# Zero rows that fill the operands of score and bias matmuls to 32 rows

**Profiler page.** The page is one execution under the profiler, slowest core; times in us unless marked ns, Lnnn a source line. Parts: engine busy times, 40 slices in busy tenths (PEclk is TensorE's granted clock), DMA queues, the critical chain, the costliest instruction groups (busy, mean ns, idle before and its releaser), DMA issues. The chain is left out here.

```text
span 3023.0 us, 33038 instructions
## 1 busy us (share of the span) xinstructions
PE 2394.2 (79%) x10689; PEld 1464.0 (48%) x10692; DVE 1312.3 (43%) x3615; ACT 862.3 (29%) x1893; POOL 241.3 (8%) x363
## 2 busy tenths in 40 slices
PE   2897888802498997878628879999989996899987
PEld 0333555501266774444414535655756664544444
DVE  2003666498655624555453544554222223244421
ACT  0001333231433412434433125454112223123311
POOL 0000000041100001111101000000011111100000
PEclk9998555555599998898868678898989998866568
DMA  3211000011000001000001010000011100000000
GB/s 109 51 52 22 2 1 1 1 37 40 18 11 21 0 1 51 14 17 11 16 13 42 1 32 11 10 10 0 0 38 32 31 16 9 17 1 1 1 1 14
DMA packets 99441, 57.13 MB, mean 19 GB/s; under 512 B 64826, under 2 KB 94345, under 8 KB 99018
## 3 DMA queue, kind: packets, MB, share of 16 engines
q1 hardware_dynamic: 83954, 51.71, 6.2%
q10 hardware_dynamic: 15384, 4.13, 0.7%
HBM read 51.95 MB, written 2.82 MB: 18 GB/s over the span
## 5 line engine op out<-in xcount | busy, mean ns | idle before, releaser
L226 PE MATMUL banks<-work 128*128 128x256 f32 (+3 forms) x1040 | 332.5, 457 | 75.6 <-POOL work L2574 37.7
L226 PEld LDWEIGHTS banks<-work 128*128 128x128 f32 (+2 forms) x1040 | 210.6, 238 | 134.0 <-issue 80.8
L304 PE MATMUL banks<-probs_T,work 128*128 128x256 f32 (+1 forms) x768 | 201.3, 388 | 11.3 <-DVE work L340 11.2
L285 PE MATMUL banks<-ident,probs 128*128 128x128 f32 x972 | 184.6, 318 | 19.6 <-DVE probs L597 13.3
L3149 PE MATMUL banks<-weights_even,x_T 128*128 128x384 f32 x512 | 177.2, 491 | 10.0 <-PEq L3065 10.0
L427 POOL TENSOR_SCALAR norm_rstd<-norm_moments 128x1 f32<-128x1 f32 x96 | 24.4, 254 | 1998.8 <-DVE norm_moments L416 1998.5
L285 PEld LDWEIGHTS banks<-ident,probs 128*128 128x128 f32 x972 | 140.6, 172 | 66.9 <-DVE probs L273 21.8
L256 ACT ACTIVATE probs<-masked_scores,neg_max 128x256 f32<-128x256 f32 (+1 forms) x264 | 131.4, 498 | 145.8 <-DVE neg_max L243 145.2
L294 ACT ACTIVATE probs_T<-banks 128x512 f32<-128x512 f32 (+1 forms) x260 | 144.2, 555 | 59.0 <-PE banks L285 58.9
L436 ACT ACTIVATE x_T<-banks 128x256 f32<-128x256 f32 x96 | 36.8, 384 | 411.0 <-PE banks L393 409.6
L304 PEld LDWEIGHTS banks<-probs_T,work 128*128 128x128 f32 (+1 forms) x768 | 120.1, 173 | 64.6 <-issue 35.4
(11 more groups left out here) (422 smaller groups left out, 4052.0 us busy)
## 6 DMA issues: line engine op xcount, KB each, us to landing
work<-input_pieces SPq DMA_DIRECT2D x144, 48.0 KB
weights_even<-in_L_ffn_w_gate SPq DMA_DIRECT2D x16, 192.0 KB, 2.6
weights_even<-in_L_ffn_w_up SPq DMA_DIRECT2D x16, 192.0 KB, 3.4
weights_even<-in_L_ffn_w_down SPq DMA_DIRECT2D x8, 384.0 KB, 4.5
weights_even<-in_L_ffn_w SPq DMA_DIRECT2D x2, 1024.0 KB
weights_odd<-in_L_attn_Wo SPq DMA_DIRECT2D x1, 2048.0 KB
weights_odd<-in_L_attn_Wq SPq DMA_DIRECT2D x8, 256.0 KB
weights_even<-in_L_xattn_W_o SPq DMA_DIRECT2D x8, 256.0 KB, 2.7
```

Of the source, the lines that this page charges most:

```text
L226: mm = pe.matmul(out[:, qt, 0:n], q[:, qt * P:(qt + 1) * P], k[:, 0:n], start=(i == 0), stop=(i == len(parts) - 1))
L285: mm = pe.transpose(self.turn_bank[u % 2][:, at:at + P], self.probs[:, u % self.PROBS, qt, kt * P:(kt + 1) * P], self.ident[:, :])
L304: mm = pe.matmul(self.value_bank[u % 2][rows, 0:S], w, self.probs_T[:, u % 3, kt * S:(kt + 1) * S], start=(kt == 0), stop=(kt == QT - 1))
```

**Starting point.**

| | before |
|---|---|
| median of three runs | 3036.0 us (3017.9 to 3040.5) |
| profiled execution | 3024.76 us, span 3023.0 us |
| TensorE matmul busy | 2394.2 us (79%) |
| TensorE weight load busy | 1464.0 us (48%) |
| VectorE busy | 1312.3 us (43%) |
| ScalarE busy | 862.3 us (29%) |
| mean granted clock of TensorE | 0.807 |

**Reference program.**

```python
# layer 0 attention: 16 heads of 16, causal, bias in every projection
# layer 2 attention: linear, 16 heads of 16
s = jnp.einsum('bhncd,bhnmd->bhncm', qc, kc)
intra = jnp.einsum('bhncm,bhnmd->bhncd', where(mask, s, 0.0), vc)
# layer 3 cross attention: 32 query heads, 8 key heads, head dimension 8
score = jnp.einsum('bhqd,bhkd->bhqk', qh, kh) / math.sqrt(HEAD_DIM)
attn = jax.nn.softmax(score, axis=-1)
out = jnp.einsum('bhqk,bhkd->bhqd', attn, vh)
return out.transpose(0, 2, 1, 3).reshape(N, S_, EMBED) @ Wfc.T + bfc
# layer 3 feed-forward: eight experts, two per token, and a shared one
down = jnp.einsum('td,ebd->teb', x, wd) + bd[None]
shared = _gelu(x @ ws_d.T + bs_d) @ ws_u.T + bs_u
```

**Patch.** Score matmuls of the first attention, the linear attention and the last cross attention read all 32 rows of a band. The bias rows of the first attention's and the last cross attention's output and of the last feed-forward part become tiles of 128 rows, zeroed by GpSimd, with the bias in row 0, and the bias matmul reads 128 rows of ones against them. The last feed-forward part thereby gets a block of its own that zeroes the tile before its weights are loaded. Nothing is copied into bands anew.

```diff
@@ linear_tail
-            pe.matmul(out, core.ones[0:1, :], bias, start=True, stop=False)
+            pe.matmul(out, core.ones[:, :], bias, start=True, stop=False)
@@ L0Attention, and the same in L3Cross
-        self.bo = a.take(D, rows=1)
+        self.bo = a.take(D)
...
     def zero_pads(self, pool):
...
+        pool.memset(self.bo, 0.0)
@@ L0Attention.run
-                        rows = slice(32 * r, 32 * r + self.HD)
+                        rows = slice(32 * r, 32 * r + 32)
@@ L3Cross.run, scores and scores_T
-                            rows = slice(32 * g, 32 * g + self.ROWS)
+                            rows = slice(32 * g, 32 * g + 32)
@@ L2Linear.run
-                            rows = slice(32 * (first_head + h), 32 * (first_head + h) + self.HD)
+                            rows = slice(32 * (first_head + h), 32 * (first_head + h) + 32)
@@ L3Ffn
-    PADDED = False
+    PADDED = True
 
     def zero_pads(self, pool):
-        pass
+        pool.memset(self.b_down, 0.0)
...
-        self.b_down = a.take(self.W + self.BOT, rows=1)
+        self.b_down = a.take(self.W + self.BOT)
...
-                        pe.matmul(out, core.ones[0:1, :], self.b_down[:, span], start=True, stop=False)
+                        pe.matmul(out, core.ones[:, :], self.b_down[:, span], start=True, stop=False)
```

More of the change, by code:

```diff
@@ L561, in load @@
         sp.dma_start(self.wo, dram["L0_attn_w_out"].rearrange("(c p) n -> p c n", p=P)).then_inc(sem, 16)
-        sp.dma_start(self.bo, dram["L0_attn_b_out"].rearrange("(a n) -> a n", a=1)).then_inc(sem, 16)
+        sp.dma_start(self.bo[0:1, :], dram["L0_attn_b_out"].rearrange("(a n) -> a n", a=1)).then_inc(sem, 16)
         self.group_load(core, sp, 0)
@@ L2074, in load @@
         get(self.wo, dram["L3_xattn_Wfc"].rearrange("(c p) n -> p c n", p=P))
-        get(self.bo, dram["L3_xattn_bfc"].rearrange("(a n) -> a n", a=1))
+        get(self.bo[0:1, :], dram["L3_xattn_bfc"].rearrange("(a n) -> a n", a=1))
     def step_at(self, h):
@@ L3488, in load @@
                          (self.ws_down, dram["L3_ffn_ws_d"].rearrange("(c p) n -> p c n", p=P)),
-                         (self.b_down[:, 0:self.W], dram["L3_ffn_bd"].rearrange("(a e) n -> a (e n)", a=1)),
-                         (self.b_down[:, self.W:], dram["L3_ffn_bs_d"].rearrange("(a n) -> a n", a=1)),
+                         (self.b_down[0:1, 0:self.W], dram["L3_ffn_bd"].rearrange("(a e) n -> a (e n)", a=1)),
+                         (self.b_down[0:1, self.W:], dram["L3_ffn_bs_d"].rearrange("(a n) -> a n", a=1)),
                          (self.w_up, dram["L3_ffn_wu"].rearrange("(c p) n -> p c n", p=P)),
```

**After the run.** Change in run time: -4.0%.

The kernel takes 2909.4 us (median of four runs, 2903.1 to 2911.3) against 3030.2 us before (four runs). The ratio is 0.9599, its 95% interval 0.9556 to 0.9642: 120.9 us less. TensorE is busy for less time, at a higher granted clock: 0.846 in the mean, 0.807 before.

What follows compares the result with a forecast made beforehand. TensorE at a lowered clock was taken to set the pace in the three attention stages; savings of 70, 17, 8 and 10 us summed to 105 off 3036, giving 2931 us, between 2855 and 3030.

Steps and rivals of the forecast that it cites:

- The main cause: Three attention stages: unfilled rows were read as the reason for TensorE's low clock, so filled rows would raise it.
- Busy is not enough: Three attention stages: TensorE is busy nearly throughout at clocks of 0.54 to 0.60, so being busy does not release the clock.
- Sizes of the two score stages: Last cross attention from 236 to 165 us, saving 70; linear attention from 56 to about 39 us, saving 17.
- the projection behind the last cross attention: Projection after the last cross attention, at clock 0.55: it would start faster, saving 8 us.
- 10 us for the first attention: First attention: VectorE becomes the limit, at most about 40 us saved; at less than half a chance, 10 us counted.
- the doubts named: First attention: only one row group works at a time, between transposes and 16-column products; gain given less than half a chance.
- The rival: Whole kernel: zero rows leave the clock, only fills and the extra block remain, 3040 us; within 1% had chance 0.22.
- The added zeroing: Small GpSimd fills and one more block, estimated to cost 4 us at most.

**Why the prediction was right, and where its steps missed.**

The forecast was 2931 us, between 2855 and 3030, and faster; it came out at 2909.4 us.

**The main cause was read rightly.** Filling the score rows with zeros raises TensorE's granted clock. The last cross attention went from 231.2 to 158.9 us as its clock rose from about 0.60 to 1.00: 72.3 us, most of the whole. With the score rows filled and the bias rows left at one, the kernel took 2936.3 us and that stage 159.8 us; with the bias rows filled and the scores left, 2997.7 us and 235.7 us. The columns and the number of matmuls are the same, and the fastest score matmul takes 587 ns at 9 rows and at 32. The products of the values beside them, which the change leaves alone, went from a median of 1061 ns to 592. The Trainium skill, "TensorE: Matmul & The Clock Gate", "Why this matters for your kernels", states that a single matmul of 32 rows takes as long as one of 128; the trace agrees, 374 ns (32 rows) and 379 ns (128 rows) for 256 float32 columns at the full clock.

**Busy is not enough.** The forecast took TensorE's busy time at a low clock as evidence that unfilled rows do not hold the clock. That stood: 48.79 busy us of 50 at 0.60 before, 45.81 of 50 at 1.00 after. The Trainium skill, "TensorE: Matmul & The Clock Gate", "What's actually happening", puts the gate down to how busy TensorE has been of late; here the busier stage had the lower clock, so the measurement decides.

**Sizes of the two score stages.** For the last cross attention, from its first score to its last product, 165 us was forecast: 142 us from scaling the 236 us by the clock, and 23 us allowed for hand-overs. It took 163.5 us. TensorE was busy for 146.7 of the 163 us from 2628 to 2791, and waited 11.6 us for VectorE's reduction of the scores; the 23 us had no row behind them, so their closeness is partly luck. For the linear attention a saving of 17 us was forecast and 17.4 measured. With the same 16 rows it took 55.0 us in the profile before and 48.8 us in the kernel with the bias rows alone filled, so the agreement to half a microsecond is luck.

**Missed: the projection behind the last cross attention.** The forecast let it start faster, for 8 us, as if its slow clock came from the stage before. With the score rows alone filled, the projection and what follows it stayed at 50.1 us and 0.55 although the score stage ran at 0.98. In the kernel before, too, that stage ended at 1.00. The clock falls in the transposes between the two, with and without the change. With one-row bias matmuls, one in three there, it stays down through the projection, and the 128-row matmuls beside them take 674 ns. With bias tiles filled to 128 rows (not 32) it is back early, and they take 379 ns after the change.

**Missed: the bias rows.** They have no term of their own in the sum. In the profile after they gave 15.3 us at that projection (11.1 with the bias rows alone filled, where the clock came back later), 12.8 us between the first attention's output projection and the next feed-forward part, and 6.2 us in the last feed-forward part, 34.3 us by the stage lengths. With the bias rows alone the kernel took 0.9898 of the time before, about 31 us of 3030 less. The 6.2 us came at an unchanged clock (0.91 over that part, 1.00 in its middle, before and after): a tile of 128 tokens took 3.92 us with one-row matmuls between those of 128 rows, and 3.24 us where all have 128. How much of the other 28.1 us is that effect and how much the clock was not separated. The bias rows are the main reason why the time lies below the forecast.

**Missed: 10 us for the first attention.** It gave nothing (293.7 and 295.3 us, clock 0.54 in both). Of the doubts named, one row group at a time, the transposes and the 16-column products, the products are the one that the runs bear out. Reading 128 rows in its scores left the clock at 0.50 to 0.55; the stage fell to 286.6 us, mostly because its 128-column score matmuls took 402 ns in place of 467 at that clock. With products of 128 columns besides, the clock went to 0.85 to 0.95 and the stage to 266.4 us. Whether wide products would do that without 128-row scores was not run.

So the sum came near partly by luck: 10 us too much for the first attention stand against some 26 us of bias rows that it left out.

**The rival, that zero rows leave the clock alone, 3040 us,** holds for the first attention and not for the two other score stages. The added zeroing cost little: the stretch with the block that zeroes the last feed-forward part's bias tile took 83.7 us against 81.2 (82.3 in the other runs that have it).

**What to carry to other kernels.**

Where TensorE is busy nearly all the time and its granted clock is at half, look at how many rows its matmuls fill, all row groups that run side by side together, before looking for idle time: here zero rows cost nothing, as the padding was already in memory. One-row bias matmuls, one in three of a short sum, kept the clock of their 128-row neighbours low in the projection and, at the full clock, still delayed them in the feed-forward part; they fill as cheaply. Where products of 16 columns stood between the scores, filling the scores alone did not raise the clock.

**What the runs showed that was not expected.**

- A filled row group alone does not hold the clock. 32 rows in one group (0.58) and 16 rows in each of two groups (0.63) left the last cross attention near the clock that two groups of 9 had (0.60); 32 rows in each of two gave 1.00. In the linear attention 24 rows in each of two groups did as much as 32, 37.7 and 37.6 us.
- What brings the clock down and what keeps it down can be two things. With the scores alone filled it reads 0.98 in the last cross attention and 0.50 at the end of the 16 transposes behind it, before any one-row bias matmul; with these it stays at 0.55 over the projection, and with 128-row ones it reads 1.00 again.
- Matmuls of few rows between those of 128 cost time at either clock: 0.68 us a tile in the last feed-forward part at 1.00, 65 ns a score matmul in the first attention at 0.50 to 0.55.
- The nine-row bf16 matmuls of the first layer, in four groups side by side, still take 629 ns before and after. A 128-row one of the same columns takes 634 ns from 1545 to 1547 us, where the clock reads 0.50, and 379 ns once it reads 1.00. So the nine-row ones seem to run at the low level, though the granted clock of their stretch reads 1.00: the trace's first record of the clock begins at about 272 us, behind them, and the mean clocks count that stretch as full.
